# Last layer of a graph network: residual rows in the output tensor, scattered rows written per round of eight tiles

## The edit

The last layer works in rounds of eight tiles. Rows of `x1` of all nodes are stored in `out` by the update stage, and only those of the edge slots in `x1_tab`. In each round `x1` is loaded for eight tiles and added. The dense tiles are stored to `out`, and then the sparse tiles of the round are scattered into `out` from SBUF, before the loads of the next round; `final_tab` is gone. A dense row of a node with edges is multiplied by 0 (`keep`), so that it becomes what was loaded from `out`. That is one instruction for each of the four blocks of a dense tile in the place of one for the whole tile. `keep` comes from the counts of the sort by way of HBM. Results have a ring of 16 buffers, loaded `x1` one of 8; `n_T`, `n_relu` and `n_scaled` have fewer.

```diff
@@ -34,6 +34,7 @@
 GROUP = 3
 LAG = 12
 PIECES = 5
+ROUND = 8
 
 
...
@@ -78,13 +79,13 @@
...
-    final_tab = nc.dram_tensor("final_tab", (EROWS, P), F32, kind="Internal").ap()
+    keep_tab = nc.dram_tensor("keep_tab", (P * LOW,), I32, kind="Internal").ap()
...
-    x1_tab = nc.dram_tensor("x1_tab", (NROWS + EROWS, P), F32, kind="Internal").ap()
+    x1_tab = nc.dram_tensor("x1_tab", (EROWS, P), F32, kind="Internal").ap()
...
+        keep = sb("keep", [P, NT, R])
...
-        dst_idx = sb("dst_idx", [P, EC, R], I32)
...
-        n_T = ring("n_T", 4, [P, 512], ctx)
-        n_relu = ring("n_relu", 4, [P, 2, 512], ctx)
+        n_T = ring("n_T", 3, [P, 512], ctx)
+        n_relu = ring("n_relu", 3, [P, 2, 512], ctx)
         n_norm2 = ring("n_norm2", 4, [P, R, P], ctx)
-        n_scaled = ring("n_scaled", 4, [P, R, P], ctx)
-        n_out = ring("n_out", 4, [P, R, P], ctx)
+        n_scaled = ring("n_scaled", 2, [P, R, P], ctx)
+        n_res = ring("n_res", 2 * ROUND, [P, R, P], ctx)
...
-        n_add = ring("n_add", 4, [P, R, P], ctx)
+        n_add = ring("n_add", ROUND, [P, R, P], ctx)
...
@@ -343,13 +346,43 @@
...
-        DRAIN = 10
+        DRAIN = 20
...
+        last = place_of["dense", L - 1, 0]
+        LAST = NT + EC
+        LOADS, JOINS, STORES, SCATTERS = 12, 13, 14, 18
+
+        def round_pair(v, offset):
+
+            at, m = divmod(v - last - offset, ROUND)
+            return [last + i for i in (ROUND * at + 2 * m, ROUND * at + 2 * m + 1)
+                    if at >= 0 and 2 * m < ROUND and i < LAST]
+
+        def round_slots(at):
+
+            some = range(last + ROUND * at, last + min(ROUND * at + ROUND, LAST))
+            return [order[r][2] for r in some if order[r][0] == "sparse"]
+
+        def round_ending(v):
+
+            at, m = divmod(v - last - SCATTERS, ROUND)
+            return (at, m) if at >= 0 and ROUND * at < LAST else None
+
+        def scattered_by(at, q):
+
+            done = sum(1 for a in range(at) for c in round_slots(a) if c % 4 == q)
+            return 64 * (uses(q, EC, 4) + done)
+
+        def kept_by(at, q):
+
+            some = range(last, last + min(ROUND * at, LAST))
+            return stores_before(last, q) + 16 * sum(1 for r in some if order[r][0] == "dense" and r % 4 == q)
...
+        def ends(n):
+            return out[n * TILE:N, :].rearrange("(p j) f -> p (j f)", j=R)
...
+                elif v == LINE_AT + 10:
+                    sp.dma_start(keep_i[:, :, :], keep_tab[0:NROWS].rearrange("(n p j) -> p n j", p=P, j=R)
+                                 ).then_inc(weights_loaded, 16)
...
-                    sp.dma_start(rows_of(x1_tab, kind, n), flat(x_out[r % 4])).then_inc(n_stored[r % 4], 16)
+                    if kind == "slot":
+                        target, rows = rows_of(x1_tab, "node", n), flat(x_out[r % 4])
+                    elif n == NT - 1:
+                        target, rows = ends(n), flat(x_out[r % 4])[0:TAIL, :]
+                    else:
+                        target, rows = rows_of(out, "node", n), flat(x_out[r % 4])
+                    sp.dma_start(target, rows).then_inc(n_stored[r % 4], 16)
...
+            sp.wait_ge(keep_ready, 1)
+            sp.dma_start(keep_tab.rearrange("(p j) -> p j", p=P), node_ids[:, :]).then_inc(map_made, 16)
+            sp.wait_ge(map_made, 32)
...
             def load_x1(v):
-                t = tile_of(v)
-                if t and t[2] == L - 1:
-                    r, kind, l, n = t
-                    if r >= 4:
-                        sp.wait_ge(f["joined"], r - 3)
-                    sp.dma_start(flat(n_add[r % 4]), rows_of(x1_tab, kind, n)).then_inc(add_loaded[r % 4], 16)
+                for r in round_pair(v, LOADS):
+                    kind, l, n = order[r]
+                    at, m = divmod(r - last, ROUND)
+                    if m == 0 and at:
+                        for q in range(4):
+                            sp.wait_ge(scattered[q], scattered_by(at, q))
+                    if at:
+                        sp.wait_ge(f["joined"], r - ROUND + 1)
+                    if kind == "sparse":
+                        source, rows = rows_of(x1_tab, "node", n), flat(n_add[r % ROUND])
+                    elif n == NT - 1:
+                        source, rows = ends(n), flat(n_add[r % ROUND])[0:TAIL, :]
+                    else:
+                        source, rows = rows_of(out, "dense", n), flat(n_add[r % ROUND])
+                    sp.dma_start(rows, source).then_inc(add_loaded[r % ROUND], 16)
...
                 t = tile_of(v)
-                if t:
+                if t and t[2] < L - 1:
                     r, kind, l, n = t
                     sp.wait_ge(f["joined"], r + 1)
-                    if l < L - 1:
-                        target, rows = rows_of(tabs[l + 1], kind, n), flat(n_out[r % 4])
-                    elif kind == "sparse":
-                        target, rows = rows_of(final_tab, "dense", n), flat(n_out[r % 4])
-                    elif n == NT - 1:
-                        target = out[(NT - 1) * TILE:N, :].rearrange("(p j) f -> p (j f)", j=R)
-                        rows = flat(n_out[r % 4])[0:TAIL, :]
-                    else:
-                        target, rows = rows_of(out, "dense", n), flat(n_out[r % 4])
-                    sp.dma_start(target, rows).then_inc(n_stored[r % 4], 16)
+                    sp.dma_start(rows_of(tabs[l + 1], kind, n), flat(n_res[r % (2 * ROUND)])).then_inc(n_stored[r % 4], 16)
+
+            def store_out(v):
+                for r in round_pair(v, STORES):
+                    kind, l, n = order[r]
+                    rows = flat(n_res[r % (2 * ROUND)])
+                    if kind == "dense":
+                        sp.wait_ge(f["joined"], r + 1)
+                        if n == NT - 1:
+                            target, rows = ends(n), rows[0:TAIL, :]
+                        else:
+                            target = rows_of(out, "dense", n)
+                        sp.dma_start(target, rows).then_inc(n_stored[r % 4], 16)
...
-                load_x1(v - 5)
                 den_out(v - 5)
                 den_in(v - 6)
                 inv_out(v - 8)
                 inv_in(v - 9)
                 store_rows(v - 9)
-
-            for c in range(EC):
-                q, w = c % 4, place_of["sparse", L - 1, c]
-                sp.wait_ge(n_stored[w % 4], stores_before(w + 1, w % 4))
-                sp.wait_ge(f["normed"], STEPS)
-                sp.wait_ge(scattered[q], 64 * (uses(q, EC, 4) + c // 4))
-                sp.dma_start(flat(n_in[q]), rows_of(final_tab, "dense", c)).then_inc(n_loaded[q], 16)
+                store_out(v)
+                load_x1(v)
+
             for q in range(4):
-                sp.wait_ge(scattered[q], 64 * 2 * uses(q, EC, 4))
+                sp.wait_ge(n_stored[q], kept_by(LAST, q))
+                sp.wait_ge(scattered[q], scattered_by(LAST, q))
...
-                    pool.tensor_tensor(out=n_scaled[q][:, :, :], in0=n_norm2[q][:, :, :], in1=wide(g2_rows[:, l, :]),
+                    pool.tensor_tensor(out=n_scaled[r % 2][:, :, :], in0=n_norm2[q][:, :, :], in1=wide(g2_rows[:, l, :]),
                                        op=ALU.mult).then_inc(f["scaled"], 1)
                     wait_alone(pool, f["scaled"], r + 1, pool_passed)
-                    if r >= 4:
-                        wait_alone(pool, n_stored[q], stores_before(r, q), pool_passed)
-                    ins = pool.tensor_tensor(out=n_out[q][:, :, :], in0=n_scaled[q][:, :, :],
+                    i = r - last
+                    if r >= 4 and i < 2 * ROUND:
+                        wait_alone(pool, n_stored[q], stores_before(min(r, last), q), pool_passed)
+                    elif i >= 2 * ROUND and order[r - 2 * ROUND][0] == "sparse":
+                        c = order[r - 2 * ROUND][2]
+                        wait_alone(pool, scattered[c % 4], scattered_by(i // ROUND - 1, c % 4), pool_passed)
+                    ins = pool.tensor_tensor(out=n_res[r % (2 * ROUND)][:, :, :], in0=n_scaled[r % 2][:, :, :],
                                              in1=wide(c_rows[:, l, :]), op=ALU.add)
                     ins.then_inc(f["joined"] if l < L - 1 else f["result"], 1)
...
+            def scatter_slots(v):
+
+                ending = round_ending(v)
+                if not ending:
+                    return
+                at, m = ending
+                slots = round_slots(at)
+                if m == 0:
+                    for q in range(4):
+                        wait_alone(pool, n_stored[q], kept_by(at + 1, q), pool_passed)
+                if m < len(slots):
+                    c = slots[m]
+                    r = place_of["sparse", L - 1, c]
+                    wait_alone(pool, f["joined"], r + 1, pool_passed)
+                    for j in range(R):
+                        pool.indirect_dma_start(
```

(82 more changed lines are left out.)

## The computation

```python
h = jnp.maximum(_layernorm(x, axis=-1), 0.0)
x = x + _L0_gnn_ref(h, edge_index, edge_attr_128, ...)      # x1
h = jnp.maximum(_layernorm(x, axis=-1), 0.0)
x = x + _L1_gnn_ref(h, src, dst, ...)

# inside _L1_gnn_ref
h = x @ Wemb
for l in range(L):                                          # L = 3
    Q = (h @ Wq[l] + bq[l]).reshape(n, H, HD)
    K = (h @ Wk[l] + bk[l]).reshape(n, H, HD)
    V = (h @ Wv[l] + bv[l]).reshape(n, H, HD)
    score = jnp.einsum('ehd,ehd->eh', K[src], Q[dst]) / scale
    score = jnp.exp(jnp.clip(score, -5.0, 5.0))
    wV = jax.ops.segment_sum(V[src] * score[:, :, None], dst, num_segments=n)
    z = jax.ops.segment_sum(score, dst, num_segments=n)
    attn = (wV / (z[:, :, None] + 1e-06)).reshape(n, D)
    h = _layernorm(h + attn @ Wo[l] + bo[l], ln1_g[l], ln1_b[l])
    ffn = jax.nn.relu(h @ W1[l] + b1[l]) @ W2[l] + b2[l]
    h = _layernorm(h + ffn, ln2_g[l], ln2_b[l])
return h
```

## Baseline

| | |
|---|---|
| median of 3 runs | 3341.28 us (3340.19 to 3341.87) |
| profiled execution | 3336.97 us, span 3335.2 us |
| busy share of the span | PE 87%, DVE 84%, ACT 77%, POOL 69%, PE weight loads 65% |
| mean granted TensorE clock | 0.965 of full speed |
| chain that ended last | PE 39%, DVE 30%, issue 15%, ACT 6%, DMA 4%, POOL 3% |
| HBM | 244.16 MB read, 170.76 MB written |

### Profiler output for the unedited kernel

How to read it: one execution, slowest core, us unless ns; L and a number is a source line. 1 busy time by engine, 2 the same in 40 slices (tenths; PEclk the granted TensorE clock), 3 DMA queues, 4 the chain that set the end, 5 groups by cost and what they waited for, 6 DMA issues and landing times.

```text
span 3335.2 us, 62762 instructions
## 1 busy us (share of the span) xinstructions
PE 2906.6 (87%) x16863; PEld 2152.1 (65%) x16863; DVE 2814.1 (84%) x7962; ACT 2554.9 (77%) x5795; POOL 2298.5 (69%) x1958
## 2 busy tenths in 40 slices
PE   7967787888878999999999999999999999999920
PEld 2326676767766677777777777777776767666710
DVE  8879999999996888888877888888889999999920
ACT  1548898898898888888888888888887887777710
POOL 2665676667205888888758888888568888777576
PEclk9989999999999999999999999999999999999965
DMA  2034565455434333333334333333355445445432
GB/s 88 2 77 152 164 191 176 152 172 158 141 124 135 105 112 110 116 107 119 99 112 129 107 106 114 108 118 107 105 156 150 147 146 155 144 144 150 127 104 78
DMA packets 270700, 417.52 MB, mean 125 GB/s; under 512 B 87484, under 2 KB 92493, under 8 KB 269606
## 3 DMA queue, kind: packets, MB, share of 16 engines
q1 hardware_dynamic: 231974, 349.26, 33.2%
q0 software_dynamic: 38400, 64.48, 7.5%
HBM read 244.16 MB, written 170.76 MB: 124 GB/s over the span
## 4 chain that ended last, share of the span: by engine, by line
PE 39%; DVE 30%; issue 15%; ACT 6%; DMA 4%; POOL 3%; SPq 2%; DVEq 1%; POOLq 0%; ACTq 0%
PE ps L1077 12%; DVE x_bn L335 6%; PE ps L1096 5%; PE ps L1095 5%; PE ps L1050 4%; DVE n_bn L335 4%; DVE n_norm L1833 4%; DVE x_sum L1559 3%; PE ps L1094 3%; DVE x_out L1575 2%; PE ps L1033 2%; POOL sorted_tab L672 2%; DVE x_sum L1569 2%; PE ps L1064 2%; SPq L604 2%
## 5 line engine op out<-in xcount | busy, mean ns | idle before, releaser
L762 POOL TENSOR_TENSOR n_scaled<-n_norm,g_rows 128x512 f32<-128x512 f32 x369 | 481.2, 1304 | 402.0 <-DVE n_norm L1833 398.4
L1077 PE MATMUL ps<-n_T,w 128*128 128x512 f32 x1476 | 704.0, 599 | 13.0 <-ACT n_relu L1319 12.6
L767 POOL TENSOR_TENSOR n_out<-n_scaled,c_rows 128x512 f32<-128x512 f32 x369 | 542.0, 1469 | 102.3 <-POOL n_scaled L762 102.3
L1296 ACT ACTIVATE n_norm<-n_in,n_sh,n_rs 128x128 f32<-128x128 f32 x1476 | 603.9, 482 | 0.0
L1095 PE MATMUL ps<-w,n_relu 128*128 128x128 f32 x2952 | 570.7, 275 | 0.0
L1096 PE MATMUL ps<-w,n_relu 128*128 128x128 f32 x2952 | 570.7, 275 | 0.0
L1319 ACT ACTIVATE n_relu<-ps,folded 128x512 f32<-128x512 f32 x738 | 462.3, 678 | 88.1 <-PE ps L1077 87.4
L1833 DVE TENSOR_SCALAR n_norm<-ps,n_bn,n_rs 128x128 f32<-128x128 f32 x1476 | 504.3, 404 | 13.5
L1095 PEld LDWEIGHTS ps<-w,n_relu 128*128 128x128 f32 x2952 | 445.8, 191 | 106.0 <-issue 106.0
L1077 PEld LDWEIGHTS ps<-n_T,w 128*128 128x128 f32 x1476 | 263.2, 191 | 325.9 <-issue 325.3
L1096 PEld LDWEIGHTS ps<-w,n_relu 128*128 128x128 f32 x2952 | 448.2, 192 | 0.0
(11 more groups left out here) (217 smaller groups left out, 6298.5 us busy)
## 6 DMA issues: line engine op xcount, KB each, us to landing
n_in<-h_tab SPq DMA_DIRECT2D x294, 256.0 KB, 2.7
h_tab<-n_out SPq DMA_DIRECT2D x246, 256.0 KB, 3.2
x_tab<-x_out SPq DMA_DIRECT2D x123, 256.0 KB, 4.1
h_tab<-h_out SPq DMA_DIRECT2D x123, 256.0 KB, 3.3
n_add<-x_tab SPq DMA_DIRECT2D x123, 256.0 KB, 3.1
x_in<-in_x SPq DMA_DIRECT2D x97, 256.0 KB, 4.0
out<-n_out SPq DMA_DIRECT2D x97, 256.0 KB, 2.6
e_rinv<-inv_tab SPq DMA_DIRECT2D x600, 32.0 KB
```

Of the source, the lines that this page charges most:

```text
L762: pool.tensor_tensor(out=n_scaled[q][:, :, :], in0=n_norm2[q][:, :, :], in1=wide(g2_rows[:, l, :]), op=ALU.mult).then_inc(f["scaled"], 1)
L767: ins = pool.tensor_tensor(out=n_out[q][:, :, :], in0=n_scaled[q][:, :, :], in1=wide(c_rows[:, l, :]), op=ALU.add)
L1077: mm = pe.matmul(bank(1 + k), w1[:, l, k * P:(k + 1) * P], n_T[r % 4][:, :], start=True, stop=True)
L1296: ins = act.activation(n_norm[r % 4][:, j, :], n_in[r % 8][:, j, :], ACT.Identity, bias=n_sh[q][:, j:j + 1], scale=n_rs[q][:, j:j + 1])
```

## Timing with the edit

The edit hardly moved the run time (+0.33%).

| | before | after |
|---|---|---|
| median | 3341.28 us | 3351.47 us (3349.91 to 3354.66, 7 runs) |
| ratio | 1 | 1.0033, 95% interval 1.0023 to 1.0043 |
| profiled execution, its span | 3336.97, 3335.2 us | 3349.91, 3348.1 us |
| busy PE, DVE, ACT, POOL | 87, 84, 77, 69% | 88, 87, 76, 68% |
| first to last `n_scaled` of the last layer | 734.9 us | 855.8 us |

The account below looks back on a forecast made before the run. The prediction took GpSimd, nearly full in the last layer, to set the pace: 3341 - 105 (shorter end) + 55 (scatters moved into the layer) + 1 (keep table), rounded to 3290 us; range 3250 to 3328.

Parts of the forecast that it names:

- -105 us at the end: Behind the last joined tile: of 131 us of scatters and DMAs about 26 us stay, so the end is about 105 us shorter.
- +55 us in the last layer: GpSimd, last layer: 88 moved scatters; some 3 us a group do not fit, 18 x 3 = about 55 us back.
- the add of `x1` on VectorE was taken as even: VectorE's dense add: four instructions in place of one of 1182 ns cost nothing, as GpSimd then sets the pace.
- only 2 us of slack in a group of four tiles: GpSimd, last layer: of 25 us a group 20.2 are busy, about 2 wait for VectorE; four scatters take 5.1.
- 6 were forecast: GpSimd, last layer: some 3 us of scatters do not fit in each group of four tiles, two groups a round.
- the forecast's way to a slower time: VectorE stands still for stores, scatters, loads, some 9 us in each of 12 rounds: about 3400; slower by over 0.2%: 0.06.

## Afterwards

### Why the prediction was wrong

Forecast were 3290 us, 1.5% faster, by a sum of -105 us at the end and +55 us in the last layer; measured were 3351.5 us, 0.33% slower.

- **The end held.** Taking the load and the scatter of 25 chunks out of the end was to save 105 us. From the start of the last scale on GpSimd to the end it went from 144.4 to 38.3 us, 106 us less.
- **The failed step: the add of `x1` on VectorE was taken as even.** The forecast said that four instructions in place of one would cost nothing, because GpSimd would set the pace. This is the main cause of the measured outcome: with one plain TENSOR_TENSOR a tile in the changed kernel the time was 3288.8 us, 62.7 us less, which is more than the whole loss of 10.2 us against the kernel before. The same four instructions put alone into the kernel before cost 69 us (3410.3). VectorE had little room for them: it was already busy for 368.4 of 400 us (2700 to 3100 us). Four adds with a factor took 2.0 us a dense tile against 1.18, for two reasons of like size. Even without stalls they take 1.13 us where one TENSOR_TENSOR takes 0.68, which is 44 us over 98 tiles. And an add that meets a TENSOR_TENSOR of GpSimd may stand until that ends: 1012 ns in the mean then, and 404 at most otherwise; of the 98 dense tiles 43 had one such stall, 20 had two and one had three. The forecast read the 1182 ns of the old add rightly as containing contention (0.68 us without), but it priced neither the longer time of four instructions nor that a split tile can be stalled twice.
- **The kind of instruction matters beside the number.** Four TENSOR_TENSOR of 128x128 a dense tile in the kernel before cost 16 us, four SCALAR_TENSOR_TENSOR 69; the adds took 56 and 124 us more of VectorE, which had been idle for 57 of the layer's 735 us. In the changed kernel, one SCALAR_TENSOR_TENSOR a dense tile takes 3302.1 us, one TENSOR_TENSOR 3288.8.
- **The scatters' cost was of the right kind, and too high in size, for a kernel that was not the measured one.** 55 us were forecast because GpSimd had only 2 us of slack in a group of four tiles. With the plain add GpSimd is nearly full, and TensorE waits 48.6 of 600 us (2500 to 3100) for gathers that GpSimd issues. That such waits come from the scatters was seen with the four small adds, where they sum up to 33.7 us over the layer with scatters and 1.9 without. The kernel with the plain add loses 56.5 us in the layer, 5.8 us in a round of eight where 6 were forecast, and takes 3288.8 us, where the forecast of 3290 lay. But this is luck in part, as the 5.8 us hold the pairs of adds too, which the forecast put at nothing. Before the first scatter the same kernel loses 1.7 us a round. If that goes on, some 4 us a round are left for the scatters, an estimate; no run has the plain add without scatters. With four small adds the scatters fit into GpSimd's waits for VectorE: leaving them out there shortens the layer by only 13 us. The parts don't add up, since each engine hides what is below the slowest.
- **The rounds were the forecast's way to a slower time, by stalls of 9 us in each of 12 rounds.** That did not happen in the layer: idle time for loads of `x1` in front of the factor adds is 23.1 us in all, 17.5 of it the last wait behind the last scatters. What the rounds do cost is bunching: with four small adds and without scatters, adds in pairs in four of eight steps take 3312.4 us, one in each step 3286.6. Even then the layer loses 84.7 us, against 70.6 with the four small adds alone in the kernel before. What these last 14 us are stays open; the smaller rings are one candidate that no run tested in the last layer.

For the edges of this case, whose `dst` crowd at the low nodes, every slot comes in the same round as the dense tile of its node or in a later one, so the scatter overwrites whatever the dense tile wrote there, and the factor changes nothing in the output. It is needed for edges that are spread over the nodes in another way. Here the four small instructions are its price, 62.7 us.

### What to carry to other kernels

Before one VectorE instruction with two SBUF inputs is split into several, price two things: the time of the pieces without stalls (here 1.13 us against 0.68), and the further chances to be caught behind an instruction of GpSimd (64 of 98 split tiles had one or more). How much of it reaches the kernel's time depends on VectorE's room: with 57 us of idle time in the layer, 56 us more of adds came out as 16 us, and 124 us more as 69. When work moves from a bare end into a busy stage, sum it up for each engine of that stage, not only for the one that takes the moved instructions. If two engines are near their limit, the one can hide what a change costs on the other: here the scatters cost 13 us in the layer beside the four small adds.

### What the runs showed of the hardware

- Where a tile was added by four TENSOR_TENSORs of VectorE in a row, GpSimd's TENSOR_TENSOR stalled a second or third of them in 2 of 196 cases, and a first or fourth in 76; with four SCALAR_TENSOR_TENSORs with a factor from SBUF it was 88 of 196 and 58. Free of stalls, the one starts every 200 ns and the other every 262 ns at 128x128. That GpSimd gets in between the slower ones is what these counts suggest; whether the read of the factor or the operation itself makes the difference was not tried.
- The granted TensorE clock over 2700 to 3100 us was 1.00 before and 0.92 after, a mean between the levels of 2.4 and 1.2 GHz. Without scatters it was 0.97 with adds in pairs and 1.00 with one tile a step, with TensorE busy for 354 and 353 of 400 us, and it was 1.00 with the four adds in the kernel before. In the changed kernel TensorE stands still for up to 4.7 us at a time for `n_norm` between 2600 and 3000 us, and each fall to the lower level there comes during or just behind a pause of over 2 us. No run isolates what this clock costs, so a part of the loss of the changed kernel may be due to it.
